# Cross-attention and expert block on one core: K and Q parts interleaved in one tile, three of six products spread by one transfer for both factors

## What was changed

K and Q of a ring slot become the two halves `[:, :, 0, :]` and `[:, :, 1, :]` of one tile `KQ`, and the parts of K and Q alternate in one tile `parts`, in the order K low, Q high, K middle, Q middle, K high, Q low. Three products (high-high and two more) are spread as before, three transfers for Q and three for K. For the other three the K part and the Q part lie side by side, and one transfer carries both, in pieces of 2 KB. A group takes nine transfers in place of twelve. The transfers of both are issued behind those of Q alone and of K alone, and count as K's on the semaphores. For group 0, ScalarE no longer issues three of K's transfers; SyncE issues these.

```diff
+ALONE = 3
-Q_SPREAD, K_SPREAD = 16 * (NPROD + 1), 16 * NPROD
+Q_SPREAD, K_SPREAD = 16 * (ALONE + 1), 16 * NPROD
...
-        qp = [sb(f"qp{i}", [P, PARTS, GT], BF16) for i in range(2)]
-        kp = [sb(f"kp{i}", [P, PARTS, GT], BF16) for i in range(2)]
-        Qs = [sb(f"Qs{i}", [P, SLOTS, GT], BF16) for i in range(RING)]
-        Kn = [sb(f"Kn{i}", [P, SLOTS, GT], BF16) for i in range(RING)]
+        parts = [sb(f"parts{i}", [P, 2 * PARTS, GT], BF16) for i in range(2)]
+        kp = [[t[:, 2 * (PARTS - 1 - n), :] for n in range(PARTS)] for t in parts]
+        qp = [[t[:, 2 * n + 1, :] for n in range(PARTS)] for t in parts]
+        KQ = [sb(f"KQ{i}", [P, SLOTS, 2, GT], BF16) for i in range(RING)]
+        Kn = [t[:, :, 0, :] for t in KQ]
+        Qs = [t[:, :, 1, :] for t in KQ]
...
             def spread_k(g):
...
-                for n, (_, part) in enumerate(PRODUCTS):
-                    if g or n >= BY_ACT:
-                        sp.dma_start(Kn[slot][ROWS[n]::8], kp[g % 2][:, part, :]).then_inc(k_in[slot], 16)
+                for n, (_, part) in enumerate(PRODUCTS[:ALONE]):
+                    sp.dma_start(Kn[slot][ROWS[n]::8], kp[g % 2][part]).then_inc(k_in[slot], 16)
...
             def spread_q(g):
...
-                for n, (part, _) in enumerate(PRODUCTS):
-                    if g or n >= BY_ACT:
-                        sp.dma_start(Qs[slot][ROWS[n]::8], qp[g % 2][:, part, :]).then_inc(q_in[slot], 16)
+                if g:
+                    for n, (part, _) in enumerate(PRODUCTS[:ALONE]):
+                        sp.dma_start(Qs[slot][ROWS[n]::8], qp[g % 2][part]).then_inc(q_in[slot], 16)
+
+            def spread_both(g):
+                slot, _ = ring(g, RING)
+                sp.wait_ge(k_parts, g + 1)
+                sp.wait_ge(q_parts, g + 1)
+                buffers_free(g)
+                for n in range(ALONE, NPROD):
+                    pair = 2 * (n - ALONE)
+                    sp.dma_start(KQ[slot][ROWS[n]::8], parts[g % 2][:, pair:pair + 2, :]).then_inc(k_in[slot], 16)
...
                 if g < 5:
                     spread_q(g + 3)
                     spread_k(g + 3)
+                    spread_both(g + 3)
...
-            def spread_k_part():
-                act.wait_ge(k_parts, 1)
-                act.wait_ge(pads[0], 2)
-                for n, (_, part) in enumerate(PRODUCTS[:BY_ACT]):
-                    act.dma_start(Kn[0][ROWS[n]::8], kp[0][:, part, :]).then_inc(k_in[0], 16)
...
             def hi_q(g):
                 dve.wait_ge(q_copied, g + 1)
                 if g >= 2:
                     slot, use = ring(g - 2, RING)
+                    dve.wait_ge(k_in[slot], K_SPREAD * use)
                     dve.wait_ge(q_in[slot], Q_SPREAD * use)
```

More of the change, by code:

```diff
@@ L42 @@
 XT_RING = 3
-BY_ACT = 3
 GATE_SPLIT = 6
@@ L351, in _ @@
             spread_q(0)
+            spread_both(0)
             spread_k(1)
@@ L354, in _ @@
             spread_q(1)
+            spread_both(1)
             clear_shift(2)
@@ L358, in _ @@
             spread_q(2)
+            spread_both(2)
             load_ctx(4)
@@ L414, in rest_of_k @@
                     pool.wait_ge(k_parts, g)
-                pool.tensor_tensor(rest_k[:, :], kf[:, :], kp[g % 2][:, 0, :], ALU.subtract).then_inc(k_rest, 1)
+                pool.tensor_tensor(rest_k[:, :], kf[:, :], kp[g % 2][0], ALU.subtract).then_inc(k_rest, 1)
             def low_k(g):
                 pool.wait_ge(k_mid, g + 1)
-                pool.tensor_tensor(kp[g % 2][:, 2, :], rest_k[:, :], kp[g % 2][:, 1, :],
+                pool.tensor_tensor(kp[g % 2][2], rest_k[:, :], kp[g % 2][1],
                                    ALU.subtract).then_inc(k_parts, 1)
@@ L425, in rest_of_q @@
                     pool.wait_ge(q_parts, g)
-                pool.tensor_tensor(rest_q[:, :], qf[:, :], qp[g % 2][:, 0, :], ALU.subtract).then_inc(q_rest, 1)
+                pool.tensor_tensor(rest_q[:, :], qf[:, :], qp[g % 2][0], ALU.subtract).then_inc(q_rest, 1)
             def low_q(g):
                 pool.wait_ge(q_mid, g + 1)
-                pool.tensor_tensor(qp[g % 2][:, 2, :], rest_q[:, :], qp[g % 2][:, 1, :],
+                pool.tensor_tensor(qp[g % 2][2], rest_q[:, :], qp[g % 2][1],
                                    ALU.subtract).then_inc(q_parts, 1)
@@ L556, in fill @@
             def fill(tile, col, done):
-                act.activation(tile[:, :, :].rearrange("p s n -> p (s n)").bitcast(F32),
-                               col[:, 0:1].to_broadcast([P, SLOTS * GT // 2]), ACT.Copy).then_inc(done, 1)
+                act.activation(tile[:, :, :].bitcast(F32),
+                               col[:, 0:1].unsqueeze(1).to_broadcast([P, SLOTS, GT // 2]), ACT.Copy).then_inc(done, 1)
             def zero_v(n):
@@ L578, in spread_q_part @@
                 act.wait_ge(pads[0], 2)
-                for n, (part, _) in enumerate(PRODUCTS[:BY_ACT]):
-                    act.dma_start(Qs[0][ROWS[n]::8], qp[0][:, part, :]).then_inc(q_in[0], 16)
+                for n, (part, _) in enumerate(PRODUCTS[:ALONE]):
+                    act.dma_start(Qs[0][ROWS[n]::8], qp[0][part]).then_inc(q_in[0], 16)
             act.wait_ge(cols_set, 3)
@@ L589, in _ @@
             copy_q(0)
-            spread_k_part()
             copy_k(1)
@@ L725, in hi_k @@
                     dve.wait_ge(k_in[slot], K_SPREAD * use)
-                dve.tensor_copy(kp[g % 2][:, 0, :], kf[:, :]).then_inc(k_hi, 1)
+                dve.tensor_copy(kp[g % 2][0], kf[:, :]).then_inc(k_hi, 1)
             def mid_k(g):
                 dve.wait_ge(k_rest, g + 1)
-                dve.tensor_copy(kp[g % 2][:, 1, :], rest_k[:, :]).then_inc(k_mid, 1)
+                dve.tensor_copy(kp[g % 2][1], rest_k[:, :]).then_inc(k_mid, 1)
             def hi_q(g):
@@ L735, in hi_q @@
                     slot, use = ring(g - 2, RING)
+                    dve.wait_ge(k_in[slot], K_SPREAD * use)
                     dve.wait_ge(q_in[slot], Q_SPREAD * use)
-                dve.tensor_copy(qp[g % 2][:, 0, :], qf[:, :]).then_inc(q_hi, 1)
+                dve.tensor_copy(qp[g % 2][0], qf[:, :]).then_inc(q_hi, 1)
             def mid_q(g):
                 dve.wait_ge(q_rest, g + 1)
-                dve.tensor_copy(qp[g % 2][:, 1, :], rest_q[:, :]).then_inc(q_mid, 1)
+                dve.tensor_copy(qp[g % 2][1], rest_q[:, :]).then_inc(q_mid, 1)
             def rest_q_own(g):
                 dve.wait_ge(q_hi, g + 1)
-                dve.tensor_tensor(rest_q[:, :], qf[:, :], qp[g % 2][:, 0, :], ALU.subtract).then_inc(q_rest, 1)
+                dve.tensor_tensor(rest_q[:, :], qf[:, :], qp[g % 2][0], ALU.subtract).then_inc(q_rest, 1)
             def low_q_own(g):
                 dve.wait_ge(q_mid, g + 1)
-                dve.tensor_tensor(qp[g % 2][:, 2, :], rest_q[:, :], qp[g % 2][:, 1, :],
+                dve.tensor_tensor(qp[g % 2][2], rest_q[:, :], qp[g % 2][1],
                                   ALU.subtract).then_inc(q_parts, 1)
```

## The computation

```python
qh = heads(q, Wq, bq)
kh = heads(k, Wk, bk)
vh = heads(v, Wv, bv)
scores = jnp.einsum('bhqd,bhkd->bhqk', qh, kh) / jnp.sqrt(jnp.float32(D_K))
attn = jax.nn.softmax(scores, axis=-1)
out = jnp.einsum('bhqk,bhkd->bhqd', attn, vh)
...
x = x + attention(layernorm(x), ctx_1024, ctx_1024)
x = x + ffn(layernorm(x))      # eight experts, top two, an expert over its capacity is dropped
```

## Baseline

| | |
|---|---|
| median of 3 runs | 160.32 us (160.3 to 164.56) |
| the profiled execution's own time | 160.72 us |
| its span in the profile | 158.9 us |
| mean granted clock of TensorE, as a share of 2.4 GHz | 0.936 |
| busy: TensorE, VectorE, ScalarE, GpSimd | 126.6, 100.3, 98.2, 63.2 us |
| chain that ended last: TensorE, SyncE's queue, VectorE, DMA | 33%, 22%, 16%, 11% |
| TensorE idle ahead of scores (L1032) until K's transfers landed | 6.8 us in 4 waits, 2.8 the longest |
| DMA packets in the whole span | 25891, 23.06 MB |

### Its profile

The page is one execution under the profiler, slowest core; times in us unless marked ns, Lnnn a source line. Parts: engine busy times, 40 slices in busy tenths (PEclk is TensorE's granted clock), DMA queues, the critical chain, the costliest instruction groups (busy, mean ns, idle before and its releaser), DMA issues.

```text
span 158.9 us, 8172 instructions
## 1 busy us (share of the span) xinstructions
PE 126.6 (80%) x3617; PEld 99.9 (63%) x3617; DVE 100.3 (63%) x268; ACT 98.2 (62%) x158; POOL 63.2 (40%) x68
## 2 busy tenths in 40 slices
PE   7749889677688939999697798979775788968881
PEld 7546567464376539967665695768674677756760
DVE  2378898975985925759657675867364328314873
ACT  8525366616979923678366767766564457786731
POOL 8465277979068815482566262038000000000000
PEclk9975999978999975999999999999999699999999
DMA  3996987696705582668556645763673400200012
GB/s 114 280 306 151 251 193 223 189 236 185 212 23 143 160 229 60 188 169 222 166 149 165 171 126 153 201 187 86 168 177 128 152 5 4 76 14 4 28 44 66
DMA packets 25891, 23.06 MB, mean 145 GB/s; under 512 B 2368, under 2 KB 23744, under 8 KB 25792
## 3 DMA queue, kind: packets, MB, share of 16 engines
q1 hardware_dynamic: 24416, 21.23, 48.7%
q10 hardware_dynamic: 1440, 1.31, 3.5%
HBM read 7.33 MB, written 2.10 MB: 59 GB/s over the span
## 4 chain that ended last, share of the span: by engine, by line
PE 33%; SPq 22%; DVE 16%; DMA 11%; issue 9%; POOL 6%; ACT 1%; DVEq 0%; POOLq 0%
SPq L316 11%; SPq L303 10%; DMA Kn<-kp 6%; DVE neg_max L766 5%; PE o L1084 5%; PE sc L1032 4%; PE xb L1011 3%; PE xb L992 3%; DMA xin<-x_nat 3%; PE st L1058 3%; PE o L1111 3%; PE xb L1003 2%; POOL qp L430 2%; POOL rest_q L426 2%; PE o L1112 2%
## 5 line engine op out<-in xcount | busy, mean ns | idle before, releaser
L766 DVE TENSOR_REDUCE neg_max<-sc 128x16 f32<-128x1024 f32 x28 | 34.2, 1223 | 23.9 <-PE sc L1032 23.8
L508 ACT ACTIVATE probs<-st 128x1024 f32<-128x1024 f32 x32 | 32.8, 1023 | 3.4 <-PE st L1058 2.0
L1032 PE MATMUL sc<-Kn,Qs 64*64 64x64 bf16 x896 | 13.6, 201 | 13.3 <-DMA Kn<-kp 6.8
L1084 PE MATMUL o<-probs,Vs 128*32 128x64 f32 x896 | 17.1, 226 | 4.6 <-issue 4.3
L1032 PEld LDWEIGHTS sc<-Kn,Qs 64*64 64x64 bf16 x896 | 10.5, 114 | 16.1 <-DMA Kn<-kp 7.2
L1084 PEld LDWEIGHTS o<-probs,Vs 128*32 128x32 f32 x896 | 14.5, 114 | 6.1 <-issue 5.5
L1058 PEld LDWEIGHTS st<-Qs,Kn 64*64 64x64 bf16 x1024 | 11.3, 111 | 10.3 <-issue 6.7
L1058 PE MATMUL st<-Qs,Kn 64*64 64x64 bf16 x1024 | 14.9, 198 | 2.3 <-ACT probs L508 1.2
L407 POOL TENSOR_SCALAR xn<-xin,mv,r 128x128 f32<-128x128 f32 x20 | 15.8, 804 | 0.4
L797 DVE RECIPROCAL recip<-o 128x32 f32<-128x32 f32 x14 | 4.9, 352 | 17.2 <-PE o L1092 17.2
L426 POOL TENSOR_TENSOR rest_q<-qf,qp 128x512 f32<-128x512 f32 x7 | 8.1, 1156 | 18.3 <-DVE qp L737 18.3
(11 more groups left out here) (103 smaller groups left out, 251.3 us busy)
## 6 DMA issues: line engine op xcount, KB each, us to landing
Kn<-kp SPq DMA_DIRECT2D x45, 128.0 KB, 2.8
Qs<-qp SPq DMA_DIRECT2D x45, 128.0 KB
xin<-x_nat SPq DMA_DIRECT2D x8, 256.0 KB, 4.5
ctx<-ctx_t SPq DMA_DIRECT2D x8, 256.0 KB, 4.5
xT<-x_t SPq DMA_DIRECT2D x8, 256.0 KB, 4.1
out<-x SPq DMA_DIRECT2D x8, 256.0 KB, 3.9
Qs<-zeros SPq DMA_DIRECT2D x8, 64.0 KB
Qs<-shiftT ACTq DMA_DIRECT2D x8, 64.0 KB
```

What stands on the lines that cost most here:

```text
L508: act.activation(probs[g % 2][:, i, :], st[:, :], ACT.Exp, scale=SCALE).then_inc(exp_done, 1)
L766: dve.tensor_reduce(neg_max[:, :, 2 * i:2 * i + 2, :].rearrange("q r l b -> q r (l b)"), sc[:, :].rearrange("q (r m k) -> q r m k", r=2, k ...
L1032: last = pe.matmul(sc[out_rows, at], Qs[g % RING][rows, p, q_cols], Kn[g % RING][rows, p, k_cols], start=True, stop=True)
L1084: last = pe.matmul(dst, Vs[g % 2][:, pair * H + 4 * i + j, :], probs[g % 2][:, i, at:at + S], start=True, stop=True)
```

## Expected

It took a loop through Q parts, SyncE's issues, landing, scores and TensorE's work as the bound; about 0.8 us from each of groups 1, 3 and 7, nothing from group 5, made 2.4 us, so 158.0 us (155.6 to 160.9).

## Timing with the edit

Change in run time: +4.9%.

The changed kernel takes 168.55 us as a median of 4 runs (167.49 to 170.61), the kernel before 161.53 us beside it. The ratio is 1.049, with a 95% interval of 1.039 to 1.060: it is slower. Some executions of each kernel are over 1.5% longer than its fastest one, and ratios are taken without these (so a ratio can differ from that of the two medians); the execution profiled after the change is one of the long ones (170.61 us, span 168.8 us), so differences of its late stretches are somewhat too large.

What follows compares the result with a forecast made beforehand.

Steps and rivals of the forecast that it cites:

- what the issues save: SyncE's issues after the last K part: six remain, ending 1.3 us earlier in group 3 and 0.4 us in group 5.
- The new wait of VectorE on K's transfers: The extra wait in hi_q: on transfers of two groups earlier, long landed, so it costs nothing.
- the landing: The last transfer of a group, now 256 KB, was taken to land 0.3 to 0.5 us later, partly repaid by fewer queue stalls.
- the 0.8 us expected from group 3: Group 3's expected gain, about 0.8 us, from issues ending 1.3 us earlier against a landing 0.3 to 0.5 us longer.
- a gain of 0.8 us in group 1: Group 1 was taken to look like group 3 and to gain about 0.8 us.
- The way to the other side: Pairs land 1.7 us later, outweighing earlier issue by 0.4 us in groups 1, 3, 7, 1.3 in 5: 162.8 us; no own chance.

## Looking back

### Why the prediction was wrong

It forecast 158.0 us from 160.3, a gain from issues that SyncE no longer makes. Measured were 168.55 us, 4.9% slower.

**The main cause is the order that the pairs force, not their pieces or the layout.** Six of a group's twelve transfers used to be issued as soon as their own factor was there. A pair needs the last part of both, so three quarters of a group's bytes now stand behind it in place of half (three transfers of 128 KB and three of 256 KB, against six of 128 KB). With the same tiles and the order of before, the kernel took 159.95 us (ratio 1.011, 0.999 to 1.024); with the changed order, and every pair cut back into two transfers of 1 KB pieces, 170.65 us (1.069, 1.047 to 1.090). The order acts in two ways: the transfers land later, and TensorE, idle for longer ahead of group 0's first scores, then runs at the lower clock.

**Right: what the issues save.** The prediction had SyncE's issues end 1.3 and 0.4 us sooner after the last K part in groups 3 and 5. They ended 1.25 and 0.56 us sooner. The new wait of VectorE on K's transfers cost nothing either, as forecast: VectorE waited for no transfer of K or Q.

**Wrong in size: the landing.** The prediction took 0.3 to 0.5 us for the larger last transfer. Measured from the start of the last issue the landing was 1.14 us longer in group 3 (2.47 to 3.61) and 1.83 us in group 5 (3.86 to 5.69), so that of the 0.8 us expected from group 3 some 0.1 us was left, and group 5 lost 1.3 us. The packets give a reason, worked out and not tested by itself: a 1 KB packet took 61.4 ns and a 2 KB packet of a pair 125 ns (an estimate from the mean of all 2 KB packets). A group's spreading costs each engine 5.9 us before (12 times 128 packets of 61.4 ns, over 16) and 6.0 us after, only later. A pair is 1.0 us of work for all engines (128 times 125 ns over 16), and SyncE issues it in 0.6 us. So a queue that SyncE had kept short by its own slowness now stands in the engines. With each pair cut into two transfers of 1 KB pieces the last one landed 2.40 and 2.43 us after its issue. It isn't mainly the loads issued next that the pairs wait for: with those held back until the pairs had landed, the landing was still 4.7 and 5.1 us, and at its end one DMA engine of sixteen was at work (share 0.06). The landing of group 5 is longer than that of group 3 before as well as after; in both kernels an instruction load of 16 KB ran during it, and none during group 3's.

The Trainium skill, page "DMA: Bandwidth & Descriptors", section "Why small descriptors are slow (HBM only)", says that transfers from SBUF to SBUF don't suffer the penalty of small pieces. By that, larger pieces had nothing to win here; the trace agrees, 125 ns against two times 61.4 ns. The Trainium skill, same page, section "Why a DMA increments its semaphore by 16 and not by 1", says that the engines of one transfer finish independently and the semaphore counts them; the share of 0.06 while TensorE waited agrees.

**Left out: groups 0 to 2.** The prediction counted a gain of 0.8 us in group 1, as one like group 3, and put groups 0 and 2 at nothing. But in the first groups K is made ahead of Q, and half of K's products now wait for Q: from the last Q part to group 2's first scores it took 8.9 us in place of 6.8. With pairs only in groups 0 to 2 the kernel took 167.61 us (160.16 beside it), as much as the whole loss; with pairs only in groups 3 to 7, 163.40 us (ratio 1.032). With group 0 alone spread as before the ratio was 1.024. In the profile after, group 3's first scores are 6.3 us late of 9.9 in all, but one profile measures this poorly: two kernels programmed alike up to there had them at 58.41 and 61.83 us.

**Left out too: the clock, whose share isn't settled.** TensorE idled 2.34 us ahead of group 0's first scores in place of 0.47, and the granted clock was 0.59 from 24 to 45 us in place of 0.92. The kernel before, made to idle 2.86 us there, lost 1.0% (0.3 to 1.7%), but its clock fell to 0.79 only. With matmuls added to the changed kernel in that idle time the ratio was 1.030 (1.014 to 1.047) in place of 1.049. With pairs in groups 0 to 2 alone, the same matmuls brought the time from 167.61 to 163.59 us (160.90 beside it), which is more than half of what these pairs had cost. So the clock may carry anything from a fifth to over half of the loss. It doesn't carry all: in that last run the clock was 0.92 as before, and it still took 9.0 us in place of 6.8 from the last Q part to group 2's first scores.

**The way to the other side was named, but too small.** The prediction put 162.8 us on pairs that land 1.7 us later in groups 1, 3, 5 and 7. The landing came near that size (1.14 and 1.83 us); missing were the start and the clock. How the loss divides between groups isn't settled: the parts, measured one at a time, don't add up.

### To carry to other kernels

Joining two transfers ties them to the later of their two inputs. Count the bytes, not only the issues, that stand behind the last input, and ask of the packets' own time whether larger pieces are cheaper for a byte; where one of 2 KB takes as long as two of 1 KB, as here, only issue time can be won. Look at the start of a kernel by itself: there the order of what is ready first may be the reverse of the steady groups', and a wait that opens ahead of TensorE can cost its clock too, as it did here. A single profile can mislead about the start; set several runs against each other.

### What the runs showed of the hardware

A packet of 2 KB within SBUF took about 125 ns (an estimate) against 61.4 ns for 1 KB, on average no cheaper for a byte. SyncE's issue of a 256 KB transfer within SBUF took as long as that of a 128 KB one (three in 1.82 to 1.84 us where it wasn't held up), so doubling the pieces does halve the issue time of a byte. The program's instructions are loaded through the same DMA engines: 28 packets of 16 KB, each 0.9 to 1.5 us of one engine. From group 3 on, the landings during which one of them ran were all longer than those of the same kind without one (2.69 to 4.18 against 2.39 to 2.47 us for single transfers, 4.71 to 5.80 against 3.59 to 3.61 us for pairs).
